# The opening of a transformer layer on eight cores: context loaded in five parts, chunk 0's key products together, and the first copies of x_hi moved

## The chip, the cores and the metric

The kernel runs on one Trainium2 chip, on all eight of its NeuronCores, with one batch element on each; no core needs another. A core has TensorE (PE: products, in 128 x 128 tiles), VectorE (DVE), ScalarE (ACT), GpSimd (POOL) and SyncE (SP), which here only issues transfers. Each works through a queue of its own in order and waits on semaphores for the others. The metric is the device time of the slowest core in microseconds.

## The reference, cut to what matters

For each batch element, x and the context are 256 rows of 1024:

```python
x = x + tanh(g_xattn) * attention(layernorm(x), ctx)   # 16 heads, 4 key/value groups, HD = 96
x = x + tanh(g_ffn) * ffn(layernorm(x))

# attention(latents, context):
hidden = concat([context, latents])                     # 512 rows
q = latents @ Wq.T;  k = hidden @ Wk.T;  v = hidden @ Wv.T
out = softmax(q @ k.T / sqrt(96)) @ v @ Wo.T

# ffn(h):
shared = (relu(h @ up_w) ** 2) @ down_w
routed = ((h @ fc1_w @ expert_w) * sum(top2(h @ gate_w))) @ fc2_w
out = layernorm(shared + routed) * gamma + beta
```

The change lies in the first stage, `k` and `v`: their context half needs nothing but loads, their latent half needs the normalised x, transposed.

## The kernel before, in words

**Split numbers.** Every operand of a product is held as a rounded high part and a low part, which is the difference of the value and its high part. A product is three: high by high, high by low, low by high, summed in one bank. ScalarE makes the high part by a copy (line 528 in its helper `copy`), and VectorE (line 763) or GpSimd (line 711) the difference. GpSimd has the weights from unit 2 on, VectorE units 0 and 1, the context and x.

**Units and chunks.** The weights come in units through a ring of four staging slots `w_st`; SP sends unit u when the low part of unit u - 4 is made. Units 0 to 7 are the key and value weights (768 columns, 384 of keys and 384 of values), one for each of the eight chunks of 128 that the inner dimension of 1024 has. Unit 0 is loaded in halves, keys first. The transposed context, `c_st`, is 256 columns for each chunk; it is loaded in four transfers of two chunks, and copied and split in the same four pieces.

**The order of the opening.** On PE: fifteen transposes of the identity, which keep it busy; then for every chunk kc a step kvA, with three parts (c_hi and kvw_hi, c_lo and kvw_hi, c_hi and kvw_lo), each of three products for the keys in banks 0 to 2 (line 1148) and two for the values in banks 3 and 4 (line 1155). After chunk 5 stand the transposes of x for tile 0 (rows 0 to 127; `ln1T`, line 1070), in two halves of four, into banks 5 and 6, and after chunk 6 those of tile 1, into banks 7 and 5. Bank 5 is thus used twice, and the second use waits until VectorE has read the first. After chunk 7 come the products of x for keys and values (kB and vB, lines 1042 to 1044).

ScalarE's queue is written out by hand. Where the change touches it, it holds for tile 1 of x: `guess_rstd` (Ln, Exp), a wait for VectorE's `shift`, two normalising activations (line 568), then the copy of unit 7, then the four copies of x_hi for both tiles. VectorE has: low parts of context and units 0 and 1, the statistics of both tiles, `inverse` (which ends in `shift`), and then the four differences x_lo, each of which waits for its copy and frees the bank.

**What comes after**, untouched: the products for queries, scores, attention and both stages of the feed-forward part. Their order on each engine comes from lists of steps, and none of these waits names a time; each follows the results of other engines or the weights.

## Time and profile before

| | us |
|---|---|
| median of 3 runs | 303.05 |
| lowest, highest | 301.35, 303.27 |
| the profiled execution | 301.92 |
| its span (first to last instruction) on the slowest core, 6 | 300.0 |
| spans of the eight cores | 299.0 to 300.0 |

The page is of core 6. In a timeline, a row is: start in us from the span's beginning, duration, engine, line, what is written and read, the number of instructions put together, and in brackets the idle time before it and what ended that. A group of three overlapping products lasts longer than its distance to the next group, since one starts before the other has ended. The table of stretches gives for each engine the busy time and the number of instructions, then the granted clock of PE, the share of the 16 DMA engines' time and the rate.

### The profile page before, as it was taken

Reading aid. Unit: us, or ns where it says so; the run is one execution under the profiler, and the core shown is the slowest. Engines: PE = TensorE matmul, PEld = TensorE weight load, DVE = VectorE, ACT = ScalarE, POOL = GpSimd, SP = SyncE. Lnnn points to the kernel's source line nnn. Section 1 sums busy time; section 2 is a strip of 40 time slices with the busy share of each in tenths; the row PEclk is TensorE's granted clock in tenths of the full one; section 3 lists DMA queues with packets and bytes.
Section 4 is the critical chain, followed back from the end, with each engine's and each line's share of the span. In section 5 each row is a group of like instructions: output and inputs, shape, how many; then the busy total and the mean of one; then the engine's idle time right before and its main releaser. Section 6 shows DMA issues by size and latency. Waiting matters only on the chain.

```text
span 300.0 us, 4233 instructions; the slowest of 8 cores (299.0 to 300.0 us)
## 1 busy us (share of the span) xinstructions
PE 287.4 (96%) x1571; PEld 248.2 (83%) x1571; DVE 155.5 (52%) x279; ACT 169.7 (57%) x278; POOL 205.8 (69%) x107
## 2 busy tenths in 40 slices
PE   5997999999999999999999999999999999999990
PEld 5997999988988988777888878898888888888780
DVE  3454541674584986876464633597666500000375
ACT  3557963557768779988651571546556554444200
POOL 0365353669788799983979323397899899998600
PEclk9999999999999999999999999999999999999997
DMA  6995261442240250343255296054666666786003
GB/s 165 278 286 187 72 159 52 142 141 69 72 140 0 73 139 11 132 147 136 76 190 148 75 251 171 10 167 174 168 186 199 181 191 226 216 242 186 34 17 125
DMA packets 13493, 42.26 MB, mean 141 GB/s; under 512 B 1824, under 2 KB 3104, under 8 KB 13472
## 3 DMA queue, kind: packets, MB, share of 16 engines
q1 hardware_dynamic: 13184, 41.98, 46.5%
q8 instruction: 13, 0.21, 0.3%
q14 instruction: 8, 0.07, 0.1%
q10 hardware_dynamic: 288, 0.00, 0.0%
HBM read 40.93 MB, written 1.05 MB: 140 GB/s over the span
## 4 chain that ended last, share of the span: by engine, by line
PE 81%; DMA 6%; POOL 5%; ACT 3%; DVE 3%; issue 1%; SPq 1%; DVEq 0%
PE bank L1042 16%; PE bank L1043 16%; PE bank L1044 16%; PE bank L1048 10%; DMA w_st<-in_w_kv 6%; PE bank L1049 5%; PE bank L1081 2%; PE bank L1240 2%; PE bank L1254 2%; PE bank L1241 2%; PE bank L1242 2%; PE bank L1255 2%; PE bank L1256 2%; POOL p_lo L711 2%; POOL w_lo L711 2%; ACT xn L568 1%
## 5 line engine op out<-in xcount | busy, mean ns | idle before, releaser
L711 POOL TENSOR_TENSOR w_lo<-w_st,w_hi 128x1024 fp32r<-128x1024 f32 x57 | 138.1, 2438 | 51.9 <-ACT w_hi L528 51.9
L528 ACT ACTIVATE w_hi<-w_st 128x1024 fp32r<-128x1024 f32 x57 | 59.6, 1052 | 22.8 <-PE bank L1044 14.3
L1048 PE MATMUL bank<-x_parts,w_hi 128*128 128x512 f32 x128 | 45.8, 402 | 0.0
L1049 PE MATMUL bank<-x_parts,w_lo 128*128 128x256 f32 x128 | 35.9, 281 | 0.0
L711 POOL TENSOR_TENSOR p_lo<-t,p_hi 128x512 fp32r<-128x512 f32 x24 | 30.7, 1291 | 4.3 <-ACT p_hi L652 4.2
L1048 PEld LDWEIGHTS bank<-x_parts,w_hi 128*128 128x128 f32 x128 | 24.1, 188 | 6.1 <-POOL w_lo L711 0.3
L1042 PE MATMUL bank<-x_parts,w_hi 128*128 128x256 f32 x96 | 27.3, 285 | 0.0
L1043 PE MATMUL bank<-x_parts,w_hi 128*128 128x256 f32 x96 | 27.1, 282 | 0.0
L1044 PE MATMUL bank<-x_parts,w_lo 128*128 128x256 f32 x96 | 27.1, 282 | 0.0
L886 DVE TENSOR_REDUCE row_max<-bank 128x1 f32<-128x512 f32 x32 | 21.6, 689 | 8.6 <-PE bank L1081 8.1
L1049 PEld LDWEIGHTS bank<-x_parts,w_lo 128*128 128x128 f32 x128 | 24.2, 189 | 0.0
L1042 PE MATMUL bank<-w_hi,h_hi 128*128 128x512 f32 x60 | 23.4, 389 | 0.0
L763 DVE TENSOR_TENSOR extra_lo<-w_st,extra_hi 128x1024 fp32r<-128x1024 f32 x1 | 2.6, 2576 | 40.1 <-ACT extra_hi L528 40.1
L1044 PE MATMUL bank<-w_hi,h_lo 128*128 128x512 f32 x60 | 23.3, 389 | 0.0
L1043 PE MATMUL bank<-w_lo,h_hi 128*128 128x512 f32 x60 | 23.3, 389 | 0.0
L711 POOL TENSOR_TENSOR kvw_lo<-w_st,kvw_hi 128x768 fp32r<-128x768 f32 x6 | 11.4, 1911 | 16.0 <-ACT kvw_hi L528 16.0
L1043 PEld LDWEIGHTS bank<-x_parts,w_hi 128*128 128x128 f32 x96 | 18.3, 191 | 0.6
L695 ACT ACTIVATE bank<-t 128x256 f32<-128x256 f32 x16 | 6.2, 389 | 21.7 <-DVE t L999 21.7
L1042 PEld LDWEIGHTS bank<-x_parts,w_hi 128*128 128x128 f32 x96 | 18.3, 190 | 0.2
L1044 PEld LDWEIGHTS bank<-x_parts,w_lo 128*128 128x128 f32 x96 | 18.3, 190 | 0.0
L649 ACT ACTIVATE t<-bank 128x512 f32<-128x512 f32 x24 | 14.4, 598 | 6.5 <-PE bank L1242 6.3
L999 DVE TENSOR_REDUCE t<-bank 128x256 f32<-128x512 f32 x16 | 11.0, 690 | 12.6 <-PE bank L1049 12.5
(187 smaller groups left out, 714.8 us busy)
## 6 DMA issues: line engine op xcount, KB each, us to landing
w_st<-in_w_down SPq DMA_DIRECT2D x20, 512.0 KB, 4.7
w_st<-in_w_up SPq DMA_DIRECT2D x16, 512.0 KB, 4.6
w_st<-in_w_q SPq DMA_DIRECT2D x12, 512.0 KB, 4.0
w_st<-in_w_o SPq DMA_DIRECT2D x12, 512.0 KB, 4.0
w_st<-in_w_kv SPq DMA_DIRECT2D x7, 384.0 KB, 7.4
w_st<-in_w_fc SPq DMA_DIRECT2D x4, 512.0 KB, 4.4
c_st<-in_ctxT SPq DMA_DIRECT2D x4, 256.0 KB, 8.2
rows<-in_x SPq DMA_DIRECT2D x2, 512.0 KB, 8.0
```

Of the source, the lines that this page charges most:

```text
L528: copy = lambda o, i_: nc.scalar.activation(o, i_, ACT.Copy)
L649: nc.scalar.activation(t32[:, k % TRING, :], bank[b][:, :], ACT.Exp, scale=SCALE)
L695: nc.scalar.activation(bank[b][:, 0:SEQ], t32[:, n % TRING, 0:SEQ], ACT.Relu).then_inc(relu_done, 1)
L711: return nc.gpsimd.tensor_tensor(out_, x32, hi.bitcast(F32), ALU.subtract)
L886: v_.reduce_max(row_max[:, tt * GROUP + h:tt * GROUP + h + 1], bank[b][:, :], AX.X).then_inc(read[b], 1)
L999: v_.reduce_sum(tile, bank[b][:, :].rearrange("p (a s) -> p s a", a=2), AX.X).then_inc(sum_done, 1)
L1042: mm(out_, w, m, start=first, stop=False)
L1043: mm(out_, w, ml, start=False, stop=False)
L1044: return mm(out_, wl, m, start=False, stop=final)
L1048: mm(bank_.rearrange("p (a s) -> p a s", a=2), w, parts, start=first, stop=False)
L1049: return mm(bank_[:, 0:SEQ], wl, parts[:, 0, :], start=False, stop=final)
L1081: mm(bank[b][:, :], q_hi[g % 2][0:HD, h, tt * P:(tt + 1) * P], k_hi[0:HD, g, :, :].rearrange("p c s -> p (c s)"), start=True, stop=True).t ...
```

## The change

It has three parts.

1. The context comes in five parts instead of four: chunks 0 and 1 alone, then in pairs. The part with chunk 1 is sent behind the values of chunk 0 and ahead of unit 1. ScalarE's copies and VectorE's differences follow the same five parts.
2. On PE, the nine products of chunk 0 for the keys stand together ahead of the six for its values. VectorE makes the low part of unit 0 in two halves, the keys' first, with a semaphore `keys_lo`; between them stand the low parts of chunks 0 and 1.
3. On ScalarE, the two copies of x_hi for tile 0 stand between the guess and the normalisation of tile 1. Before, they followed the copy of unit 7.

```diff
...
+C_PARTS = [(0, 1), (1, 2), (2, 4), (4, 6), (6, 8)]
+C_PART = [n for n, (a, b) in enumerate(C_PARTS) for _ in range(a, b)]
...
         w_loaded = [sem(f"w_loaded{s}") for s in range(STAGES)]
-        keys_loaded, keys_hi = sem("keys_loaded"), sem("keys_hi")
+        keys_loaded, keys_hi, keys_lo = sem("keys_loaded"), sem("keys_hi"), sem("keys_lo")
         w_hi_done, w_ready, w_ready_dve, w_used = sem("w_hi_done"), sem("w_ready"), sem("w_ready_dve"), sem("w_used")
-        c_loaded = [sem(f"c_loaded{n}") for n in range(KC // 2)]
+        c_loaded = [sem(f"c_loaded{n}") for n in range(len(C_PARTS))]
         c_hi_done, c_ready = sem("c_hi_done"), sem("c_ready")
...
             def load_ctx(n):
-                sp.dma_start(c_st[:, 2 * n:2 * n + 2, :],
-                             ctxT[2 * n:2 * n + 2].rearrange("k p s -> p k s")).then_inc(c_loaded[n], 16)
+                part = slice(*C_PARTS[n])
+                sp.dma_start(c_st[:, part, :], ctxT[part].rearrange("k p s -> p k s")).then_inc(c_loaded[n], 16)
...
             sp.dma_start(w_st[:, 0, KW:KVW], first[:, KW:KVW]).then_inc(w_loaded[0], 16)
+            load_ctx(1)
             load_unit(1)
-            load_ctx(1)
+            load_ctx(2)
             load_unit(2)
             load_unit(3)
-            load_ctx(2)
+            load_ctx(3)
             load_unit(4)
             load_x(0)
             load_unit(5)
             load_x(1)
-            load_ctx(3)
+            load_ctx(4)
             load_unit(6)
...
                 act.wait_ge(c_loaded[n], 16)
-                copy(c_hi[:, 2 * n:2 * n + 2, :], c_st[:, 2 * n:2 * n + 2, :]).then_inc(c_hi_done, 1)
+                part = slice(*C_PARTS[n])
+                copy(c_hi[:, part, :], c_st[:, part, :]).then_inc(c_hi_done, 1)
...
-            def normalise(n):
+            def normalise(n, guess=True):
                 tt = n % TT
-                guess_rstd(tt)
+                if guess:
+                    guess_rstd(tt)
                 act.wait_ge(shift_ready, n + 1)
...
             copy(kvw_hi[:, 0, KW:KVW], w_st[:, 0, KW:KVW]).then_inc(w_hi_done, 1)
+            split_c(1)
             split_w(1)
-            split_c(1)
+            split_c(2)
             split_w(2)
             split_w(3)
-            split_c(2)
+            split_c(3)
             split_w(4)
             split_w(5)
             normalise(0)
-            split_c(3)
+            split_c(4)
             split_w(6)
-            normalise(1)
+            guess_rstd(1)
+            for half in range(2):
+                x_split(("ln1T", 0, half), x1_hi)
+            normalise(1, False)
             split_w(7)
-            for tt in range(TT):
-                for half in range(2):
-                    x_split(("ln1T", tt, half), x1_hi)
+            for half in range(2):
+                x_split(("ln1T", 1, half), x1_hi)
             act.dma_start(tg[:, 0:1], g_x.partition_broadcast(P)).then_inc(g_loaded, 16)
...
                 dve.wait_ge(c_hi_done, n + 1)
-                two = slice(2 * n, 2 * n + 2)
-                lo(c_lo[:, two, :], c_st[:, two, :], c_hi[:, two, :]).then_inc(c_ready, 1)
+                part = slice(*C_PARTS[n])
+                lo(c_lo[:, part, :], c_st[:, part, :], c_hi[:, part, :]).then_inc(c_ready, 1)
...
             link(v_.tensor_scalar(neg_mask[:, :], ident[0:GROUP, 0:GROUP], -1.0, None, ALU.mult))
+            dve.wait_ge(keys_hi, 1)
+            lo(kvw_lo[:, 0, 0:KW], w_st[:, 0, 0:KW], kvw_hi[:, 0, 0:KW]).then_inc(keys_lo, 1)
             split_c(0)
-            dve.wait_ge(keys_hi, 1)
-            split_w(0)
+            split_c(1)
+            dve.wait_ge(w_hi_done, 1)
+            lo(kvw_lo[:, 0, KW:KVW], w_st[:, 0, KW:KVW], kvw_hi[:, 0, KW:KVW]).then_inc(w_ready_dve, 1)
             split_w(1)
-            split_c(1)
             split_c(2)
+            split_c(3)
             for tt in range(TT):
                 dve.wait_ge(x_loaded[tt], 16)
...
                 statistics(tt, op)
                 if tt == TT - 1:
-                    split_c(3)
+                    split_c(4)
                 inverse(tt)
...
-                    for part, (wp, cp) in enumerate(((wh, c_hi), (wh, c_lo), (wl, c_hi))):
+                    parts = ((wh, c_hi), (wh, c_lo), (wl, c_hi))
+                    if first:
+                        for part, (wp, cp) in enumerate(parts):
+                            if part == 0:
+                                pe.wait_ge(keys_hi, 1)
+                                pe.wait_ge(c_hi_done, 1)
+                            else:
+                                pe.wait_ge(c_ready if part == 1 else keys_lo, 1)
+                            for t in range(HT):
+                                mm(bank[BANK["kA", t][0]][:, 0:SEQ], wp[:, t * P:(t + 1) * P], cp[:, 0, :],
+                                   start=part == 0, stop=False)
+                        pe.wait_ge(w_hi_done, 1)
+                    for part, (wp, cp) in enumerate(parts):
                         start, stop = first and part == 0, final and part == 2
                         if part == 0:
-                            pe.wait_ge(c_hi_done, kc // 2 + 1)
-                            if first:
-                                pe.wait_ge(keys_hi, 1)
-                            else:
-                                pe.wait_ge(w_hi_done, kc + 1)
+                            pe.wait_ge(c_hi_done, C_PART[kc] + 1)
+                            pe.wait_ge(w_hi_done, kc + 1)
                         elif part == 1:
-                            pe.wait_ge(c_ready, kc // 2 + 1)
+                            pe.wait_ge(c_ready, C_PART[kc] + 1)
                         else:
                             unit_split(pe, U_KV + kc)
-                        for t in range(HT):
+                        for t in range(HT) if not first else ():
                             b = BANK["kA", t][0]
                             op = mm(bank[b][:, 0:SEQ], wp[:, t * P:(t + 1) * P], cp[:, kc, :], start=start, stop=stop)
                             if stop:
                                 op.then_inc(full[b], 1)
-                        if first and part == 0:
-                            pe.wait_ge(w_hi_done, 1)
                         for tt in range(TT):
```

ScalarE, around the normalisation of tile 1. `rstd<-mv` and `rstd<-rstd` are the guess, `xn` is normalised, `x_parts<-bank` copies x_hi. Before:

```order
L557 ACTIVATE rstd_105<-mv,eps 128x1
L559 ACTIVATE rstd_105<-rstd_105 128x1
L568 ACTIVATE xn<-rows,shift,rstd 128x512 x2
L528 ACTIVATE kvw_hi<-w_st 128x768
L528 ACTIVATE x_parts<-bank 128x4x128 x4
```

And in the changed kernel:

```order
L562 ACTIVATE rstd_105<-mv,eps 128x1
L564 ACTIVATE rstd_105<-rstd_105 128x1
L532 ACTIVATE x_parts<-bank 128x4x128 x2
L574 ACTIVATE xn<-rows,shift,rstd 128x512 x2
L532 ACTIVATE kvw_hi<-w_st 128x768
L532 ACTIVATE x_parts<-bank 128x4x128 x2
```

Two of the four copies moved ahead of the normalisation and of unit 7.

PE, from the identity's transposes to the end of chunk 0. Before:

```order
L1061 MATMUL bank<-ident 128x128 x15
L1148 MATMUL bank<-c_hi,kvw_hi 128x256 x3
L1155 MATMUL bank<-kvw_hi,c_hi 128x384 x2
L1148 MATMUL bank<-c_lo,kvw_hi 128x256 x3
L1155 MATMUL bank<-kvw_hi,c_lo 128x384 x2
L1148 MATMUL bank<-c_hi,kvw_lo 128x256 x3
L1155 MATMUL bank<-kvw_lo,c_hi 128x384 x2
```

And in the changed kernel:

```order
L1073 MATMUL bank<-ident 128x128 x15
L1156 MATMUL bank<-c_hi,kvw_hi 128x256 x3
L1156 MATMUL bank<-c_lo,kvw_hi 128x256 x3
L1156 MATMUL bank<-c_hi,kvw_lo 128x256 x3
L1175 MATMUL bank<-kvw_hi,c_hi 128x384 x2
L1175 MATMUL bank<-kvw_hi,c_lo 128x384 x2
L1175 MATMUL bank<-kvw_lo,c_hi 128x384 x2
```

Two groups of key products moved ahead of the first group of values; their number is the same.

VectorE, from its first low parts to the statistics. Before:

```order
L763 TENSOR_TENSOR c_lo<-c_st,c_hi 128x512
L763 TENSOR_TENSOR kvw_lo<-w_st,kvw_hi 128x768 x2
L763 TENSOR_TENSOR c_lo<-c_st,c_hi 128x512 x2
L851 BN_STATS bn<-rows 128x6 x2
```

And in the changed kernel:

```order
L772 TENSOR_TENSOR kvw_lo<-w_st,kvw_hi 128x384
L772 TENSOR_TENSOR c_lo<-c_st,c_hi 128x256 x2
L772 TENSOR_TENSOR kvw_lo<-w_st,kvw_hi 128x384
L772 TENSOR_TENSOR kvw_lo<-w_st,kvw_hi 128x768
L772 TENSOR_TENSOR c_lo<-c_st,c_hi 128x512 x2
L863 BN_STATS bn<-rows 128x6 x2
```

The low part of the values of unit 0, which SP's unit 4 waits for, now stands behind that of context chunk 1.

## Rows read from the trace of the kernel before

**Rows 1.** The page: the span, and the chain that ended last, by engine.

```profile
span 300.0 us, 4233 instructions; the slowest of 8 cores (299.0 to 300.0 us)
...
PE 81%; DMA 6%; POOL 5%; ACT 3%; DVE 3%; issue 1%; SPq 1%; DVEq 0%
...
```

**Rows 2.** The view by core: span and granted clock of core 0.

```profile
...
core 0: 299.1 us, clock 0.996
...
```

**Rows 3.** Timeline, core 0, PE: first product of x (start, duration, what).

```profile
...
29.98 0.28 PE L1042 MATMUL bank<-x_parts,kvw_hi 128*128 128x256 f32 x1
...
```

**Rows 4.** Timeline, core 6, PE, to the first product of x.

```profile
...
4.87 1.01 PE L1148 MATMUL bank<-c_hi,kvw_hi 128*128 128x256 f32 x3
7.88 1.01 PE L1155 MATMUL bank<-kvw_hi,c_hi 128*128 128x384 f32 x2 [1.99 <-ACT kvw_hi L528]
8.68 0.84 PE L1148 MATMUL bank<-c_lo,kvw_hi 128*128 128x256 f32 x3
9.32 0.84 PE L1155 MATMUL bank<-kvw_hi,c_lo 128*128 128x384 f32 x2
...
12.52 0.84 PE L1148 MATMUL bank<-c_lo,kvw_hi 128*128 128x256 f32 x3
...
22.90 1.03 PE L1070 MATMUL bank<-ident,xn 128*128 128x128 f32 x8
...
25.41 0.62 PE L1148 MATMUL bank<-c_hi,kvw_lo 128*128 128x256 f32 x3
...
26.22 0.60 PE L1070 MATMUL bank<-ident,xn 128*128 128x128 f32 x4
28.38 0.63 PE L1070 MATMUL bank<-ident,xn 128*128 128x128 f32 x4 [1.56 <-DVE x_parts L763]
28.77 0.60 PE L1148 MATMUL bank<-c_hi,kvw_hi 128*128 128x256 f32 x3
...
30.26 0.52 PE L1148 MATMUL bank<-c_hi,kvw_lo 128*128 128x256 f32 x3
...
30.97 0.28 PE L1042 MATMUL bank<-x_parts,kvw_hi 128*128 128x256 f32 x1
...
```

**Rows 5.** Timeline, core 6, ACT, 18 to 30 us.

```profile
...
23.66 0.20 ACT L559 ACTIVATE rstd<-rstd 128x1 f32<-128x1 f32 x1
24.71 1.52 ACT L568 ACTIVATE xn<-rows,shift,rstd 128x512 f32<-128x512 f32 x2 [0.84 <-DVE shift L798]
26.13 0.83 ACT L528 ACTIVATE kvw_hi<-w_st 128x768 fp32r<-128x768 f32 x1
26.87 1.54 ACT L528 ACTIVATE x_parts<-bank 128x512 fp32r<-128x512 f32 x3
29.05 0.60 ACT L528 ACTIVATE x_parts<-bank 128x512 fp32r<-128x512 f32 x1 [0.64 <-PE bank L1070]
...
```

**Rows 6.** Timeline, core 6, DVE, 24 to 30 us.

```profile
...
24.46 0.21 DVE L798 TENSOR_SCALAR shift<-mv,rstd 128x1 f32<-128x1 f32 x1
27.54 1.89 DVE L763 TENSOR_TENSOR x_parts<-bank,x_parts 128x512 fp32r<-128x512 f32 x3 [2.87 <-ACT x_parts L528]
...
```

**Rows 7.** Timeline, core 6, POOL, 23 to 29 us.

```profile
...
23.52 1.84 POOL L711 TENSOR_TENSOR kvw_lo<-w_st,kvw_hi 128x768 fp32r<-128x768 f32 x1 [2.75 <-ACT kvw_hi L528]
27.04 1.81 POOL L711 TENSOR_TENSOR kvw_lo<-w_st,kvw_hi 128x768 fp32r<-128x768 f32 x1 [1.68 <-ACT kvw_hi L528]
...
```

**Rows 8.** Timeline, core 0, ACT: the copy of unit 5.

```profile
...
17.51 0.85 ACT L528 ACTIVATE kvw_hi<-w_st 128x768 fp32r<-128x768 f32 x1 [2.18 <-DMA w_st<-in_w_kv]
...
```

**Rows 9.** Stretches of core 6 (length, busy by engine, clock, DMA share, GB/s).

```profile
...
4.90:6.00 1.10, 0.98 (x4) 0.69 (x3) 0.69 (x1) 0.00 (x0) 0.00 (x0) 1.00 0.56 110
7.90:10.00 2.10, 2.10 (x8) 2.10 (x9) 0.96 (x1) 0.47 (x1) 0.00 (x0) 1.00 1.02 317
14.00:20.00 6.00, 6.00 (x45) 6.00 (x44) 2.65 (x8) 2.08 (x4) 5.03 (x3) 1.00 0.96 274
...
```

**Rows 10.** Timeline, core 6, SP's queue: unit 4 issued.

```profile
...
8.91 0.33 SPq L484 DMA_DIRECT2D w_st<-in_w_kv  x1
...
```

## The prediction

> **What bounds the kernel now.** I read the page first. The reader is to see that TensorE carries 81% of the chain that ended last, and that the rest of the chain is small pieces [rows 1]; so only what lets TensorE start or run earlier can pay. The second view is the timeline of PE on core 6, the slowest core and the one of the page. It shows two halts only: 1.99 us before 7.88 us, for the values of chunk 0, and 1.56 us before 28.38 us, where the last transposes of x wait for VectorE to free bank 5 [rows 4]. The first product of x follows at 30.97 us, and from there to the end of the span 269.03 us pass [rows 1, 4]. On core 0 the first product of x is at 29.98 us in a span of 299.1, which leaves 269.12 [rows 2, 3]. A core that starts this product 1 us sooner thus ends 1 us sooner. That is how I price the change: by what it does to the start of the first product of x (line 1042), one to one.
>
> The third view tells what leads up to that start. Core 0 copies unit 5 at 17.51 us, after 2.18 us of waiting for its transfer [rows 8]; from there to its first product of x 12.47 us pass [rows 3, 8]. Transfers are nearly continuous in that stretch (DMA share 0.96 to 1.02, 274 to 317 GB/s) [rows 9]. So the opening is bound by transfers until unit 5 has landed, and after it by a relay ScalarE, VectorE, TensorE, GpSimd.
>
> **Part 1: the copies of x_hi for tile 0 between guess and normalisation of tile 1.** Before, ScalarE ends its Exp for tile 1 at 23.86 us, idles 0.84 us for the shift, normalises from 24.71, copies unit 7 from 26.13 and only then, at 26.87, copies x_hi of tile 0 [rows 5]. VectorE's difference for it starts at 27.54 [rows 6], which frees bank 5; so TensorE, which had finished the transposes of the half before at 26.82, stands until 28.38 [rows 4].
>
> After, worked out on core 6:
> - The two copies start at about 23.88 us. Three of them took 1.54 and one alone 0.60 [rows 5], so they follow each other every 0.47 us; ScalarE is free again at 23.88 + 0.94 = 24.82. The shift starts at 24.46 and takes 0.21 [rows 6], so it is no longer what ScalarE waits for. Normalisation starts at 24.82 instead of 24.71: the copies cost 0.11 us of ScalarE, the rest lies in the 0.84 of idle time.
> - Both copies need TensorE's transposes of tile 0, which end at 23.93 [rows 4]; the first half is done by then, and the second is wanted only at 24.35. No wait, with 0.4 us to spare.
> - VectorE is free once the shift is out at 24.67 and needs about 0.7 us for the half in bank 5 (three took 1.89) [rows 6]: the bank is free near 25.4. The last transposes can follow the normalised half (24.82 + 1.52 = 26.34). The 1.56 us halt is gone.
> - What is late next? Chunk 7 needs unit 7's copy: it starts 0.11 us later, at 26.24, and ends at 27.07. Chunk 7's first two parts could start near 27.2 instead of 28.77; they take 30.26 - 28.77 = 1.49 [rows 4] and end at 28.7. The third part needs GpSimd's low part of unit 7. GpSimd began 0.08 us after the copy's end and took 1.81 [rows 5, 7]: 27.07 + 0.08 + 1.81 = 28.96. Chunk 6 shows how TensorE follows it: GpSimd ends at 25.36, the third part starts at 25.41 and gives way to the next work at 26.22, so 0.05 and 0.81 us [rows 4, 7].
> - The first product of x: 28.96 + 0.05 + 0.81 = 29.82 us instead of 30.97. Gain 1.15 us. Its operands are there by then: tile 1's copies start at 26.24 + 0.74 = 26.98 and end at 28.05, VectorE follows the first by 0.67 and needs about 1.3 for two, so 28.95 [rows 5, 6].
> - Without GpSimd's limit it would be 27.2 + 1.49 + 0.71 = 29.40, a gain of 1.57: the upper end. The lower end is nothing, if the two copies or the normalisation slip by what the halt gives. I take 1.15, since each of its terms is a row of this very stretch.
>
> Later work gives nothing back by the rows: ScalarE, VectorE and GpSimd start their next tasks from TensorE's results, so all of it moves together, and two cores whose starts differ by 0.99 us have the same remainder to 0.1 us.
>
> **Part 2: context in five parts.** The same bytes in the same order, but for chunk 1's 128 KB, which now precede unit 1 instead of following it; from unit 2 on the queue holds the same bytes ahead of each transfer. One more transfer is issued by SP, one more copy by ScalarE and one more difference by VectorE, all before 9 us, where these engines wait for transfers anyway. Values of chunk 0 have 128 KB less ahead of them: at 317 GB/s [rows 9] they land 0.4 us sooner. VectorE now does chunk 1's low part ahead of the values' low part, and behind that SP waits to send unit 4 (8.91 us before [rows 10]). The values' difference is half as long now, so I put that at plus or minus 0.3 us; its cover is the queue: from 7.9 to 10 us the transfers run at a share of 1.02 without unit 4 [rows 9]. Effect on unit 5's landing: 0, with bounds from a gain of 0.3 us (beyond it the statistics of x, not unit 5, hold ScalarE) to the loss given as a rival below.
>
> One rule speaks against this part. In the profile a slow stretch exists already: 110 GB/s from 4.9 to 6 us against 317 from 7.9 to 10 [rows 9]. The Trainium skill, page "DMA: Bandwidth & Descriptors", section "Bandwidth", asks for transfers of 1 MiB or more and shows a lower rate for small ones. Its table has 138 GB/s for 64 KB; by that the two chunks of 128 KB would take some 1 us longer together, an estimate from that page. No row here isolates a transfer of 128 KB, so the sum keeps 0 and the rival has its own price.
>
> **Part 3: chunk 0's key products together.** Three of the nine run at 4.87 us already; six more move from behind the values into the halt before 7.88. At the pace of that stretch a group of keys and one of values follow each other every 0.64 us (8.68 to 9.32) [rows 4], so two groups, 1.28 us of TensorE, leave the queue behind 7.88. On core 6 TensorE then has no halt up to the transposes at 22.90, so chunks 1 to 5 come up to 1.3 us sooner. That buys nothing for the end: chunk 6 waits for unit 6's copy and low part, both set by transfers and GpSimd. It makes the transposes of tile 0 safer against Part 1's new wait. Cost and gain 0.
>
> **Sum.** 0 + 0 - 1.15 us. The profiled execution took 301.92 us with a span of 300.0; that makes 300.77. The median of the runs shown is 303.05, 1.1 above it, and one of the three lies at 301.35, so I cannot say which is typical; from the middle of the two, 302.49, I get **301.3 us**. A measurement of this kernel can tell about 1%, 3 us, from no change; this gain is a third of that.
>
> **Rivals.**
> - *The transfers get slower.* If the small parts fall in the slow stretch, 256 KB at 110 GB/s take 2.4 us, at 317 0.8: everything queued behind lands 1.6 us later, unit 5 too, and with it the first product of x. Result -1.15 + 1.6 = +0.4: 302.9, slower than before; it decides from a delay of 1.15 us in unit 5's landing. For it: 110 GB/s are there without any cause that the rows name. Against: the transfers outstanding overlap, and the rows read per partition are as long as before. Chance 0.10.
> - *TensorE stays at its lower level for longer.* The half pace of 8.68 us (0.84 us a group) is still there at 12.52, though the clock column says 1.00; later the same group takes 0.52 [rows 4, 9]. That is 1.2 against 2.4 GHz. The change breaks up TensorE's work before 9 us differently. At low pace a chunk of six groups takes 3.84 us, at full pace about 2.1: 0.45 us lost for each microsecond. ScalarE now waits in its queue for the transposes of tile 0, with normalisation and unit 7's copy behind; 1.28 us less work ahead plus 0.4 to spare pay for low pace until about 17 us. At 19.6 the gain is used up; at 22 the kernel is 1.1 slower: 303.6. Against: filling the halt is more work for TensorE there, not less. None of the halts gets longer by the sum above. Chance 0.05.
> - *GpSimd is not late, or transfers come sooner*: 1.57, or 1.15 + 0.3 us of gain: 300.9. Chance 0.12.
> - *Given back or never had*: the two copies slip behind transposes, or a later engine holds the start that was won: 302.5. Against it stand the equal remainders above. Chance 0.08.
>
> The forecast (a gain between 0.8 and 1.5 us) has 0.63; 0.02 is left for what I do not see.
>
> **Range.** The cases with a gain span 300.8 to 301.7; the others reach 302.9. The origin is uncertain by itself from 301.35 to 303.27. Moved by 1.15 this gives 300.2 to 302.1; widened to the larger gain below and to the case of slower transfers above: 299.9 to 303.2. Faster by over 1% needs 3 us, twice the largest gain above: 0.07, for the scatter of the runs, which reaches over 1.9 us. Within 1%: 0.90. Slower by over 1%: 0.03, a long stay at the lower level.
>
> **What would show it.** On PE no halt before the last transposes of x, a halt of about 0.3 us before the third part of chunk 7 with GpSimd named, and the first product of x 12.5 - 1.15 = 11.3 us after unit 5's copy on core 0. On ScalarE normalisation of tile 1 right behind two copies, without its 0.84 us of idle time. Unit 5's copy still at 17.4 to 18.0 us. The prediction is wrong if unit 5's copy moves by more than 0.5 us, if ScalarE waits for the transposes of tile 0, or if the time from the first product of x to the end is no longer 269.1.

## The result, and the profile after

The kernel after takes 301.0 us (median of 20 executions), the kernel before 301.9 us beside it on the same chip (also 20); the ratio is 0.9959, with an interval of 0.9945 to 0.9973. Medians of single kernels may hold executions in which the chip ran slower; ratios are of undisturbed ones alone. The change gives 0.4%, or 1.24 us of 301.9 (0.8 to 1.7): a gain that can be measured, and well under 1%. The forecast of 301.3 us was 0.3 us too high. The profiled execution took 300.21 us, against 300.77 in the sum of the prediction.

The page of after: the span, and the chain that ended last by engine. They answer to [rows 1].

```profile
span 298.4 us, 4237 instructions; the slowest of 8 cores (297.0 to 298.4 us)
...
PE 81%; POOL 5%; DMA 5%; ACT 4%; DVE 3%; issue 1%; SPq 1%; DVEq 0%
```

The chain keeps its 81% of TensorE; a gain of one or two microseconds in 300 is too small for these shares. It is seen in the timeline of PE on core 0, which answers to [rows 3] and, core for core, to the end of [rows 4]:

```profile
24.59 1.04 PE L1082 MATMUL bank<-ident,xn 128*128 128x128 f32 x8
25.47 0.59 PE L1170 MATMUL bank<-c_hi,kvw_hi 128*128 128x256 f32 x3
...
27.31 0.62 PE L1170 MATMUL bank<-c_hi,kvw_lo 128*128 128x256 f32 x3 [0.19 <-POOL kvw_lo L720]
...
28.12 0.28 PE L1054 MATMUL bank<-x_parts,kvw_hi 128*128 128x256 f32 x1
```

All eight transposes of this place now stand in one row: the halt of 1.56 us between two groups of four [rows 4] is gone. The new halt stands where the prediction put it, before the third part of chunk 7 and with GpSimd named, and measures 0.19 us. The first product of x starts at 28.12.

ScalarE on core 0 copies unit 5 here:

```profile
16.85 0.85 ACT L532 ACTIVATE kvw_hi<-w_st 128x768 fp32r<-128x768 f32 x1 [2.31 <-DMA w_st<-in_w_kv]
```

From that copy to the first product of x 11.27 us pass, against 12.47 before [rows 3, 8]. I call this interval the relay from here on, and the time from the first product of x to the end of the core's span the remainder. Taken the same way on every core:

| us | before | after |
|---|---|---|
| unit 5's copy starts (mean of 8 cores) | 17.69 (17.40 to 18.00) | 17.38 (16.81 to 18.03) |
| relay, 7 cores | 12.47 to 12.48 | 11.26 to 11.28 |
| relay, the eighth core | 12.97 (core 6) | 11.58 (core 4) |
| first product of x to the end | 268.9 to 269.4 | 268.9 to 269.2 |

So the relay is 1.21 us shorter on the seven cores, and nothing is given back. The eighth waits for unit 6's transfer. In before that core was the slowest one, so the slowest span falls by more than the relay does: 300.0 to 298.4.

How the relay got shorter is on ScalarE, core 3 (the slowest, the one of the page), which answers to [rows 5]:

```profile
23.20 0.20 ACT L564 ACTIVATE rstd<-rstd 128x1 f32<-128x1 f32 x1
23.31 1.07 ACT L532 ACTIVATE x_parts<-bank 128x512 fp32r<-128x512 f32 x2
24.27 1.51 ACT L574 ACTIVATE xn<-rows,shift,rstd 128x512 f32<-128x512 f32 x2
25.68 0.84 ACT L532 ACTIVATE kvw_hi<-w_st 128x768 fp32r<-128x768 f32 x1
26.41 0.59 ACT L532 ACTIVATE x_parts<-bank 128x512 fp32r<-128x512 f32 x1
```

The copies fill what was 0.84 us of idle time. The normalisation follows the Exp by 24.27 - 23.20 = 1.07 us; before it was 24.71 - 23.66 = 1.05 [rows 5]. Two copies cost ScalarE 0.02 us. Behind them the relay is set as worked out: VectorE and GpSimd on core 3, answering to [rows 6, 7], then PE, answering to [rows 4]:

```profile
24.12 1.28 DVE L772 TENSOR_TENSOR x_parts<-bank,x_parts 128x512 fp32r<-128x512 f32 x2
27.10 1.29 DVE L772 TENSOR_TENSOR x_parts<-bank,x_parts 128x512 fp32r<-128x512 f32 x2 [1.70 <-ACT x_parts L532]
```

```profile
26.59 1.84 POOL L720 TENSOR_TENSOR kvw_lo<-w_st,kvw_hi 128x768 fp32r<-128x768 f32 x1 [1.70 <-ACT kvw_hi L532]
```

```profile
7.63 0.62 PE L1175 MATMUL bank<-kvw_lo,c_hi 128*128 128x384 f32 x2 [0.21 <-DVE kvw_lo L772]
9.34 0.59 PE L1170 MATMUL bank<-c_hi,kvw_hi 128*128 128x256 f32 x3 [1.09 <-ACT kvw_hi L532]
...
28.48 0.62 PE L1170 MATMUL bank<-c_hi,kvw_lo 128*128 128x256 f32 x3 [0.18 <-POOL kvw_lo L720]
...
29.29 0.28 PE L1054 MATMUL bank<-x_parts,kvw_hi 128*128 128x256 f32 x1
```

Read the links one after another: copy of unit 7 at 25.68, GpSimd from 26.59 to 28.43, TensorE's third part at 28.48, first product of x at 29.29. That is 3.61 us behind the copy; before it was 30.97 - 26.13 = 4.84 [rows 4, 5].

The stretches of core 3, which answer to [rows 9]:

```profile
4.90:6.00 1.10, 1.10 (x7) 1.10 (x7) 0.10 (x1) 0.18 (x1) 0.00 (x0) 1.00 0.88 231
7.90:10.00 2.10, 1.01 (x7) 0.72 (x7) 0.77 (x1) 0.91 (x2) 0.00 (x0) 1.00 1.01 342
14.00:20.00 6.00, 5.97 (x42) 5.55 (x42) 3.71 (x8) 2.53 (x5) 4.36 (x3) 1.00 0.97 313
```

Transfers still fill the time up to unit 5 (shares 0.97 and 1.01). One thing is not as forecast: PE is busy for 1.01 of the 2.10 us after 7.90, where core 6 of before was busy throughout [rows 9], and it now halts for 1.09 us ahead of chunk 1.

### The profile page after: what moved, and what is told of

It is laid out like the page before. It is cut to its first block, busy times and chain, and to the rows that moved or that the text cites. A ratio compares the mean times of both kernels' runs of the same rounds, so it can differ in the third digit from the quotient of the medians.

```text
span 298.4 us, 4237 instructions; the slowest of 8 cores (297.0 to 298.4 us)
## 1 busy us (share of the span) xinstructions
PE 286.7 (96%) x1571; PEld 245.6 (82%) x1571; DVE 156.2 (52%) x281; ACT 169.7 (57%) x279; POOL 205.2 (69%) x107
## 3 DMA queue, kind: packets, MB, share of 16 engines
HBM read 40.93 MB, written 1.05 MB: 141 GB/s over the span
## 4 chain that ended last, share of the span: by engine, by line
PE 81%; POOL 5%; DMA 5%; ACT 4%; DVE 3%; issue 1%; SPq 1%; DVEq 0%
PE bank L1054 16%; PE bank L1056 16%; PE bank L1055 16%; PE bank L1060 10%; PE bank L1061 5%; DMA w_st<-in_w_kv 5%; PE bank L1093 2%; PE bank L1260 2%; PE bank L1274 2%; PE bank L1261 2%; PE bank L1262 2%; PE bank L1275 2%; PE bank L1276 2%; POOL p_lo L720 2%; POOL w_lo L720 2%; ACT xn L574 1%
## 5 line engine op out<-in xcount | busy, mean ns | idle before, releaser
L532 ACT ACTIVATE w_hi<-w_st 128x1024 fp32r<-128x1024 f32 x57 | 59.6, 1052 | 22.8 <-DMA w_st<-in_w_down 13.4
L1011 DVE TENSOR_REDUCE t<-bank 128x256 f32<-128x512 f32 x16 | 11.0, 690 | 12.6 <-PE bank L1061 12.5
```

What stands on the lines that cost most here:

```text
L532: copy = lambda o, i_: nc.scalar.activation(o, i_, ACT.Copy)
L1011: v_.reduce_sum(tile, bank[b][:, :].rearrange("p (a s) -> p s a", a=2), AX.X).then_inc(sum_done, 1)
```

## The experiments

The main theory (A in the expectations) is the prediction's: the moved copies give the whole gain, and context in five parts and the new order of chunk 0 give nothing. Its rivals give a share of it, or a hidden loss, to those two parts of the change, by way of the transfers or of TensorE's work; each expectation says what they would show. The moved copies are independent of the other two parts in the code, so they can be run without them, and the two without the copies. Ratios are to the kernel before, run beside each.

**Only the copies moved** (`e1_copies_only`). The kernel before, with the third part of the change alone:

```diff
...
-            normalise(1)
+            guess_rstd(1)
+            for half in range(2):
+                x_split(("ln1T", 0, half), x1_hi)
+            normalise(1, False)
             split_w(7)
-            for tt in range(TT):
-                for half in range(2):
-                    x_split(("ln1T", tt, half), x1_hi)
+            for half in range(2):
+                x_split(("ln1T", 1, half), x1_hi)
```

> The kernel before with part 3 of the change alone: the two copies of x_hi for tile 0 stand between guess and normalisation of tile 1; context in four parts and chunk 0 as before. Theory A (the moved copies carry the gain): from unit 5's copy to the first product of x 11.26 us on nearly every core, as in the changed kernel, instead of 12.48; unit 5's copy at 17.4 to 18.0 us as before; ratio to before 0.996 (0.9945 to 0.9973), some 300.7 us. Theory B (in the profiled run of the changed kernel unit 5's copy comes at 16.81 to 18.03 us instead of 17.40 to 18.00, so the smaller parts or the key products carry half of the gain): unit 5's copy does not move, and the ratio is 0.998, some 301.3 us. Theory C (without the key products moved ahead, a core with TensorE at low pace holds ScalarE at the transposes of tile 0): some cores take over 11.6 us from unit 5's copy to the first product of x.

Measured: ratio 0.9951 (0.9926 to 0.9976) against before. Unit 5's copy and the first product of x on core 0, 11.27 us apart:

```profile
18.20 0.84 ACT L528 ACTIVATE kvw_hi<-w_st 128x768 fp32r<-128x768 f32 x1 [1.50 <-DMA w_st<-in_w_kv]
...
29.47 0.28 PE L1045 MATMUL bank<-x_parts,kvw_hi 128*128 128x256 f32 x1
```

The relay is 11.26 to 11.28 us on seven cores, and unit 5's copy stands at 17.71 in the mean, where it stood before. On the eighth, core 7, the relay is 11.42: TensorE starts the transposes of tile 0 there 4.77 us behind unit 5's copy, against 3.62 on core 0, and the two copies start 0.24 us after the Exp instead of 0.11. That is the wait of Theory C, too small to matter here. The ratio is that of the whole change, within the intervals.

**All but the copies** (`e2_no_copies`). The kernel after, with the diff above undone.

> The changed kernel with the order of ScalarE's copies put back: context in five parts and chunk 0's key products together, nothing else. Theory A: the halt of 1.56 us before the last transposes of x is back, 12.48 us from unit 5's copy to the first product of x, ratio to before 1.000 (0.9985 to 1.0015), some 301.9 us. Theory B: unit 5 lands 0.3 to 0.5 us sooner on the mean of the eight cores, ratio 0.998, some 301.3 us.

Measured: ratio 1.0009 (0.9989 to 1.0029), relay 12.47 to 12.52 us on six cores, 12.83 on one that waits for unit 6, unit 5 at 17.50. Context in five parts and the new order of chunk 0 are worth nothing together, by the interval between a gain of 0.3 us and a loss of 0.9. That one doesn't hide a loss of the other was not run; the relays and unit 5's copy show neither. The eighth core, 3, shows something new. Its timeline of PE:

```profile
27.55 0.89 PE L1079 MATMUL bank<-ident,xn 128*128 128x128 f32 x4 [1.55 <-DVE x_parts L769]
28.09 0.99 PE L1167 MATMUL bank<-c_hi,kvw_hi 128*128 128x256 f32 x3
28.88 0.84 PE L1172 MATMUL bank<-kvw_hi,c_hi 128*128 128x384 f32 x2
...
31.69 0.28 PE L1051 MATMUL bank<-x_parts,kvw_hi 128*128 128x256 f32 x1
```

And its stretch from 28 to 30 us (columns as in [rows 9]):

```profile
28.00:30.00 2.00, 2.00 (x11) 2.00 (x10) 1.29 (x3) 0.86 (x2) 0.89 (x4) 0.50 0.42 45
```

The halt of 1.55 us is back, and right behind it the granted clock is 0.50, the level of 1.2 GHz, until about 31 us. The groups of chunk 7 follow each other every 0.64 us where they need 0.35, and the relay is 14.03 us, 1.55 more than beside it. So this halt could cost twice: once as idle time, and on a core now and then by the clock. It is rare: seven cores of before and the other seven of this run have the same halt, 1.54 to 1.57 us, and keep a granted clock of 1.00 behind it. What sets core 3 apart, the rows don't show.

**VectorE makes unit 7's low part** (`e3_dve_unit7`). In the kernel after; it takes GpSimd's 1.84 us out of the relay:

```diff
-LO_DVE = [U_KV, U_KV + 1, UNITS - 1]
+LO_DVE = [U_KV, U_KV + 1, U_KV + 7, UNITS - 1]
...
                     x_split(("ln1T", tt, half), x1_hi)
+                if tt == 0:
+                    split_w(U_KV + 7)
...
-            for u in range(U_KV + 2, U_Q + RING - 1):
-                split_w(u)
```

> The changed kernel, but VectorE makes the low part of unit 7, between its differences for tile 0 and tile 1 of x, where it idles 1.70 us; GpSimd does not. It tests whether GpSimd's low part of unit 7 is what is late next. If so: VectorE needs 0.96 us where GpSimd needs 1.84, the halt of PE before the third part of chunk 7 is gone, and the first product of x comes 10.8 us after unit 5's copy instead of 11.26 (the copy of unit 7 ends 8.49 after it, VectorE's low part 9.5, its two differences for tile 1 10.75, and the first product of x waits for them). Ratio to before 0.9945, some 300.3 us. Rival: VectorE's differences for tile 1 are pushed behind unit 7 by more than that, and the first product of x waits for them until 11.3 or later: no gain over the changed kernel, 0.996.

Measured: ratio 0.9945 (0.9919 to 0.9970); relay 10.81 to 10.84 us on five cores. On core 0, VectorE and then PE:

```profile
26.05 0.96 DVE L772 TENSOR_TENSOR kvw_lo<-w_st,kvw_hi 128x768 fp32r<-128x768 f32 x1 [1.14 <-ACT kvw_hi L532]
```

```profile
27.64 0.52 PE L1170 MATMUL bank<-c_hi,kvw_lo 128*128 128x256 f32 x3
...
28.35 0.30 PE L1054 MATMUL bank<-x_parts,kvw_hi 128*128 128x256 f32 x1
```

The third part starts without a halt: GpSimd was what set the end of the relay in after, and is worth 0.44 us of it. In the time of the kernel that is not separated yet, since the interval overlaps that of after. Core 3 has a relay of 11.00, and two cores show what comes next. On core 6 it is unit 6's transfer (relay 11.94), seen on ACT:

```profile
22.23 0.84 ACT L532 ACTIVATE kvw_hi<-w_st 128x768 fp32r<-128x768 f32 x1 [1.01 <-DMA w_st<-in_w_kv]
```

On core 4 (relay 12.85) it is the clock. PE, the stretch from 12 to 14 us, and ACT of core 4:

```profile
9.04 0.62 PE L1175 MATMUL bank<-kvw_lo,c_hi 128*128 128x384 f32 x2 [0.96 <-DVE kvw_lo L772]
10.58 0.98 PE L1170 MATMUL bank<-c_hi,kvw_hi 128*128 128x256 f32 x3 [0.92 <-ACT kvw_hi L532]
11.35 0.84 PE L1175 MATMUL bank<-kvw_hi,c_hi 128*128 128x384 f32 x2
...
15.83 0.84 PE L1170 MATMUL bank<-c_lo,kvw_hi 128*128 128x256 f32 x3
```

```profile
12.00:14.00 2.00, 2.00 (x10) 2.00 (x10) 0.22 (x1) 1.48 (x3) 1.30 (x1) 0.50 0.91 273
```

```profile
24.54 1.09 ACT L532 ACTIVATE x_parts<-bank 128x512 fp32r<-128x512 f32 x2 [1.57 <-PE bank L1082]
```

TensorE idles 0.96 us ahead of the last values of chunk 0 and 0.92 ahead of chunk 1, and then runs at half its clock until 16.5 us; up to 9.04 it had gone at full pace. Its transposes of tile 0 come late, and ScalarE, which now waits for them ahead of the normalisation, stands for 1.57 us. This is the mechanism of the prediction's second rival, on one core of this execution.

**Context in eight parts** (`e4_eight_parts`). The kernel after with one transfer, one copy and one difference for each chunk; the edits that put the three additional ones into the queues, in the same places, are left out here:

```diff
-C_PARTS = [(0, 1), (1, 2), (2, 4), (4, 6), (6, 8)]
+C_PARTS = [(n, n + 1) for n in range(8)]
...
```

> The changed kernel with the context in eight parts of one chunk each, 128 KB, in the same places of the queues: three transfers, three copies and three differences more. Theory A (a transfer's size does not matter here, since rows of 1 KB per partition stay as they are and transfers overlap): unit 5's copy at 16.8 to 18.1 us, DMA rate from 10 to 20 us as before near 290 GB/s; ratio to before 0.996 as for the changed kernel. Rival, the rule for large transfers (the Trainium skill, page DMA: Bandwidth & Descriptors, section Bandwidth): each small part costs, unit 5's copy moves later. Its price from the rows of before: 512 KB in small parts ahead of unit 5 at 110 instead of 317 GB/s are 4.8 instead of 1.7 us, so up to 3 us, 304 us; half of that is 302.3.

Measured: ratio 0.9969 (0.9945 to 0.9992); unit 5's copy at 17.43 in the mean, against 17.38. The stretch from 14 to 20 us of core 3:

```profile
14.00:20.00 6.00, 6.00 (x45) 6.00 (x44) 4.98 (x10) 2.94 (x6) 5.19 (x3) 1.00 0.99 325
```

325 GB/s with parts of 128 KB, 313 in after on the same core; the mean of the eight cores is 320 and 319. So these small transfers cost nothing that can be seen while others are queued behind them. The relay is 11.35 to 11.37 us on seven cores, 0.1 more than in after: one more copy of context stands on ScalarE between the copies of units 5 and 6. The eighth, core 6, has 11.90, with unit 6's copy 4.76 us behind unit 5's instead of 4.22.

**256 KB more ahead of unit 5** (`e5_more_bytes`). The kernel after, with one more transfer of context between x of tile 0 and unit 5, into memory that is in use only later; VectorE waits for it ahead of that use (not shown):

```diff
             load_x(0)
+            sp.dma_start(spare[:, :, :], ctxT[0:2].rearrange("k p s -> p k s")).then_inc(spare_loaded, 16)
             load_unit(5)
...
```

> The changed kernel with one more transfer of 256 KB (two chunks of the context again, into memory that nothing reads) in SP's queue between x of tile 0 and unit 5. Theory: up to unit 5's landing the opening is bound by bytes, and what comes later is a relay of fixed length. 0.26 MB at 290 to 310 GB/s are 0.85 to 0.9 us: the mean of unit 5's copy over the eight cores goes from 17.4 to 18.3 us, the relay to the first product of x stays at 11.26, the rest at 269.1; the time is 0.9 us over the changed kernel's, ratio to before 0.999. Rival: the transfers have slack at that place, since unit 5 is issued 6 us before it lands; unit 5's copy stays near 17.4 us and the ratio at 0.996.

Measured: unit 5's copy at 18.59 in the mean, 1.2 us later than in after; relay 11.26 to 11.29 us on seven cores (11.38 on one), remainder 269.06 in the mean; ratio 0.9987 (0.9968 to 1.0006) against before. The opening is bound by transfers up to unit 5, and in the trace the delay arrives at the end undiminished; the ratios put the loss against after at 0.8 us, with intervals that hold 1.2 as well. The 1.2 us are above the 0.8 that 256 KB at 317 GB/s give. Unit 5's copy scatters over 1 to 1.5 us between cores, and even the mean of eight cores is 17.69, 17.71 and 17.21 us in before, e1 and e8, which have the same transfers. So the excess may be scatter.

**More work ahead of the transposes** (`e6_ten_more`, `e7_thirty_more`). The kernel after with 10 or 30 transposes of the identity ahead of chunk 4, into a bank that is free:

```diff
...
                     kc = s[1]
+                    if kc == 4:
+                        keep_busy(NBANK - 1, 10)
...
```

> The changed kernel with ten more transposes of the identity on PE ahead of chunk 4, about 1.0 us of work at full pace that gives nothing. It measures the slack that ScalarE's new wait for the transposes of tile 0 has. On most cores of the changed kernel these transposes end 1.1 us before ScalarE wants the second half. Theory: relay from unit 5's copy to the first product of x still 11.26 us (11.2 to 11.5) on most cores. Rival (the wait is already on the edge): 11.9 us and more on most cores.

> The same with thirty transposes, about 3.1 us. Theory of the new wait: 1.2 us of slack are used up, ScalarE stands before the first copy of x_hi for about 1.9 us with the normalisation of tile 1 and unit 7's copy behind it; relay 13.1 us (12.8 to 13.4), ratio to before 1.002. Rival: TensorE catches up in its own halts and the relay stays under 12 us; ratio 0.997.

Ten cost TensorE 1.0 us to its next group (17.76 to 18.77 on core 0), thirty 3.2 (17.13 to 20.32). With ten, in a single execution, the relay is 11.26 or 11.27 us on three cores only, where "most" was expected. On three more the copies start 0.27 us after the Exp instead of 0.11, and the relay is 11.44 to 11.67, with the rest of the difference ahead of unit 6's copy; on core 7 it is 11.72 from unit 6's transfer. On core 5, where TensorE fell to half its clock at 10.54 us, it is 12.43, with this on ACT:

```profile
24.39 1.09 ACT L532 ACTIVATE x_parts<-bank 128x512 fp32r<-128x512 f32 x2 [1.02 <-PE bank L1082]
```

With thirty the relay is 12.87 to 14.83 us, above the expected 13.4 on five of the eight cores, and the ratio is 1.0039 (1.0017 to 1.0060), slower than before and than the 1.002 expected. ACT of core 0:

```profile
25.28 1.09 ACT L532 ACTIVATE x_parts<-bank 128x512 fp32r<-128x512 f32 x2 [2.87 <-PE bank L1082]
```

The wait that the change adds on ScalarE is thus real and priced: once TensorE is late for the transposes, the wait goes to the end one to one (2.87 us of wait and 2.97 more relay on core 0, 3.43 and 3.56 on core 7).

After has less in hand than the 1.28 + 0.4 us of the prediction, and its rows show why. Core 3, POOL and PE:

```profile
18.96 1.83 POOL L720 TENSOR_TENSOR kvw_lo<-w_st,kvw_hi 128x768 fp32r<-128x768 f32 x1 [0.98 <-ACT kvw_hi L532]
```

```profile
20.84 0.62 PE L1170 MATMUL bank<-c_hi,kvw_lo 128*128 128x256 f32 x3 [0.17 <-POOL kvw_lo L720]
...
21.66 1.04 PE L1082 MATMUL bank<-ident,xn 128*128 128x128 f32 x8
```

The transposes of tile 0 stand behind chunk 5, and chunk 5 waits for GpSimd's low part of unit 5. However early TensorE is with the chunks before, the transposes start 21.66 - 18.03 = 3.63 us behind unit 5's copy at the earliest; no core of the ten kernels has less than 3.62. ScalarE wants their first half 23.31 - 18.03 = 5.28 us behind that copy, and that half takes 0.63 (22.01 to 22.64 on core 1 of e6). So 1.0 us is all that can be in hand. Core 2 of after, where TensorE was at half its clock until 13.4 us, starts them 4.45 us behind and has 0.2.

**The copies and VectorE for unit 7 alone** (`e8_copies_dve7`). The kernel before with the two edits that pay (those of e1 and e3, as the runs are called in short), and context and chunk 0 as they were.

> The kernel before with the moved copies and with VectorE making the low part of unit 7, between its differences for tile 0 and tile 1; context in four parts, chunk 0 as before. Theory: both effects are of the relay, so it has 10.82 us as with the rest of the change; ratio to before 0.994, 300.2 us. It also has no idle time of TensorE between chunk 0's key products and its values beyond that of the kernel before, so no core should show half the granted clock after 14 us in the opening, as one of eight did with VectorE's unit 7 in the changed kernel. Rival: the parts of the context and the key products are needed to keep PE ahead of ScalarE's wait; relays over 11.3 us on two or more cores, ratio 0.996 or more.

Measured: 300.02 us, ratio 0.9924 (0.9906 to 0.9942) against before: 2.3 us, the lowest ratio of all kernels here, and clear of that of after. Relay 10.81 to 10.86 us on seven cores. The eighth, core 3, has 11.87 and is the slowest; ACT there:

```profile
21.30 0.63 ACT L528 ACTIVATE c_hi<-c_st 128x512 fp32r<-128x512 f32 x1 [0.52 <-DMA c_st<-in_ctxT]
22.25 0.84 ACT L528 ACTIVATE kvw_hi<-w_st 128x768 fp32r<-128x768 f32 x1 [0.32 <-DMA w_st<-in_w_kv]
```

The last context and unit 6 are late here. With the relay shortened twice, these transfers are next on such a core.

## Why the prediction was right, and where it missed

- **The forecast and its origin.** The gain was worked out as 1.15 us and came out at 1.24 (0.8 to 1.7). The time that it was taken from, 302.49 us, lies 0.6 above the 301.9 measured beside after, and the medians differ by only 0.9. These two errors partly cancel in the 301.3, and that is luck.
- **Pricing by the first product of x.** Right. The remainder is 268.7 to 269.5 us on each of the eight cores of all ten kernels profiled, while that start moves between 27.4 and 32.1 us. Nothing was given back; that rival falls.
- **Part 1, the copies.** The mechanism holds link by link, and e1 and e2 show that it is the whole change. Its size was 1.15 us and is 1.21. The mis-sized term is the cost of the two copies to ScalarE: 0.11 us by the sum, 0.02 at the normalisation and 0.00 at unit 7's copy, which starts 7.65 us behind that of unit 5 in both kernels. I let the copies start when the Exp's row ends, 0.22 us after it starts; in the trace they start 0.11 after it, since rows of ScalarE overlap at their ends. In the other direction, behind unit 7's copy I had 3.58 us and measured 3.61 to 3.62: GpSimd's operation takes 1.84 us here, where I had 1.81.
- **What is late next.** Right: GpSimd's low part of unit 7. The halt is 0.18 to 0.19 us, where the prediction had about 0.3; e3 takes it away and finds 0.44 us behind it. The prediction's upper end of 1.57 for the relay without GpSimd was too low: e3 and e8 reach 12.47 - 10.81 = 1.66.
- **Part 2, context in five parts, put at nothing.** Right by e2 and e4. The Trainium skill's rule ("DMA: Bandwidth & Descriptors", section "Bandwidth") that small transfers have a lower rate gave an estimate of 1 us of loss in the prediction; no loss is seen in this case, where other transfers are queued: unit 5's copy comes no later in the mean, with five parts (17.38 and, in e2, 17.50 us against 17.69) or with eight (17.43); a loss under 0.5 us couldn't be told in these means. The first rival, with its 110 GB/s, falls too: from 4.9 to 6 us the mean of the eight cores is 127 GB/s in before and 240 in after.
- **The sign that did appear.** The prediction was to be wrong if unit 5's copy moved by more than 0.5 us. In the mean it moved by 0.31, but on cores 0, 4, 5 and 7 it comes 0.53 to 0.92 us sooner. That sign was drawn too narrow to tell anything: e1, whose transfers are those of before, has this copy between 16.78 and 18.27 us, where before had 17.40 to 18.00. So it is taken as scatter between executions, and the gain doesn't rest on it, since the relay is measured from that copy.
- **Part 3, key products together, put at nothing for the end.** Right by e2. But two reasons missed. "None of the halts gets longer" was read from core 6 alone, whose TensorE had no halt between 7.88 and 22.9 us; core 3 of after halts 1.09 us ahead of chunk 1. A halt of 0.4 us or more at just that place stands on 7 of 24 cores with the old order (before, e1, e8) and on 19 of 24 with the new (after, e2, e3): TensorE is done with chunk 0 sooner and meets unit 1's copy too early. So of the 1.28 us that the step was to win, chunk 1 starts only 0.4 sooner (9.48 against 9.87 us, means of these 24 cores each). The second reason, that the won time is in hand for the transposes, fails by GpSimd's low part of unit 5: no more than 1.0 us can be in hand (see e6).
- **The rival of the lower level.** It didn't decide the result, but its mechanism exists on single cores: in e3 and e6 the granted clock fell to 0.50 behind a halt ahead of chunk 1, and the copies' new wait cost 1.57 and 1.02 us. The profiled execution of after has such a stretch too, on core 2, at 0.50 from 10 to 13 us; it ends early enough for a relay of 11.27 us. Of the two sentences against this rival one failed, that no halt gets longer. The other, that filling the halt is more work for TensorE, held as far as can be told, and only the pace shows it. The column of the granted clock says 1.00 while groups go at half pace, as on core 3 of before, where a row has 0.84 us up to 13.88 us and 0.51 from then on:

```profile
13.24 0.84 PE L1155 MATMUL bank<-kvw_hi,c_lo 128*128 128x384 f32 x2
13.88 0.60 PE L1148 MATMUL bank<-c_hi,kvw_lo 128*128 128x256 f32 x3
14.31 0.51 PE L1155 MATMUL bank<-kvw_lo,c_hi 128*128 128x384 f32 x2
```

Counted by pace, TensorE is at the lower level at some time between 10 and 20 us on 11 of the 24 cores with the old order (before, e1, e8) and on 8 of 56 with the new (all other kernels). So the new order seems to end the low pace earlier; 6 of the 11 are in the one execution of before. Core 3 of before starts the transposes of tile 0 5.48 us behind unit 5's copy. With the copies moved, the new wait would have cost some 0.8 us there (an estimate from the figures in e6: 5.48 + 0.63 - 5.28).

- **A gain not in the sum.** Behind the halt of 1.55 us the clock can fall (e2, core 3, 1.55 us more), on one of the 15 cores of before and e2 that have it in full. The change takes this halt away.
- **The own-time sum.** 300.77 us against 300.21. The relay explains 0.06. Some 0.5 more is luck of the execution: core 6, from which the sum was worked out, had a relay of 12.97 us because of unit 6's transfer, and the slowest core of after, core 3, had no such wait.

Open: whether the new order of chunk 0 makes the longest stays at the lower level more or less frequent. Past 12.5 us it is 3 cores of 24 with the old order and 8 of 56 with the new, and the one that lasts longest, to 16.5 us, is with the new (e3, core 4); that is too few to tell. e8 gains 2.3 us (1.8 to 2.8) where its relay is 1.65 shorter. The spans recorded for every execution show where the rest lies: the mean over all cores falls by 1.66 us, from 299.20 to 297.54, and that of the slowest core by 2.14, from 300.29 to 298.15. So the slowest core stands less far above the others; why, the six executions don't show. The interval of e8 overlaps that of e3, so leaving the first two parts of the change out shows no cost, and isn't shown to gain.

## What to carry to other kernels

Look for a wait in front of an engine that stands in the middle of a relay, and ask what else that engine owes to others: work that fits into its idle time is free, and here two copies of 0.5 us each, most of them in 0.84 us of idle time, took 1.2 us off the end. Work out who is late next before you count the gain, and test that as an edit of its own: here it was worth another 0.4 us of the relay. An order that fills one halt may bring the engine too early to the next, and the halts of a single core are not those of the kernel: compare all eight.

## What the runs showed of the hardware

- TensorE's granted clock fell to 0.50 right behind a halt of 1.55 us in otherwise dense work (e2, core 3), behind two halts of 0.96 and 0.92 us (e3, core 4), and behind two of 0.77 and 0.58 (after, core 2). The length of a halt alone doesn't decide it: 14 other halts of 1.54 to 1.57 us in before and e2 did nothing, nor did 1.57 on core 4 of after and 1.83 on core 3 of e3. A fall lasted about 3 to 6 us, and a group then follows the next every 0.64 us instead of 0.35.
- The granted clock reads 1.00 early in a span while groups go at half pace (before, core 3, up to 13.88 us). The pace of like groups tells the level there.
- Two copies of 128x512 from a bank to memory take ScalarE 0.96 us to its next instruction (23.31 to 24.27), though a single copy's row has 0.59.
- The low part of a weight (128x768) takes GpSimd 1.84 us and VectorE 0.96.
- Context in transfers of 128 KB moved as fast as in transfers of 256 KB while others were outstanding: 320 and 319 GB/s from 14 to 20 us, means of eight cores (e4, after).
